# Two late v units, ordered row reloads and shorter GpSimd pieces in a one-core language-model layer

### What does this kernel compute?

```python
h = embed(x) * 16                       # four tables, projected to 256 channels
u = layernorm(h)
x1 = u @ w1.T + b1                      # "x1 units"
xc = silu(depthwise_conv3(x1))
y  = scan(xc, sigmoid(A), B, C) + D*xc  # linear in time: per channel a 128x128 Toeplitz product
v  = silu(u @ v1.T + c1)                # "v units"
h  = h + (y * v) @ w2.T + b2
f  = layernorm(h)
shared = (silu(f @ sw1 + sb1) * (f @ sw3 + sb3)) @ sw2 + sb2
out = sum over 2 experts of (gelu(f @ w1[e] + b1[e]) @ w2[e] + b2[e]) / 2
return h + (shared + out) / 2           # a token's experts follow from its index modulo 8
```

### What does the change do?

In the last group the projection order is x1 units (0, 2, 1, 3 by number), then v units; two of the v units (positions 6 and 7) are computed inside the sequence stage, behind rows 3 and 7. The sequence stage starts when two of the last group's four x parts are there instead of three; the other two are turned behind row 0. The two parts of a reloaded row have a semaphore each, and a part is issued only when the part three ahead of it has landed; the h load of slot 0 goes ahead of the last row, the first_row load and the weight pieces behind it. GpSimd's addition to h_in (1024 columns) becomes four of 256, each with its own signal; the ex_lo subtraction becomes two of 512; the bias of h row 1 is added behind the first zc_lo of slot 1. In the last slot ScalarE takes hid_hi of unit 6 ahead of the activation of unit 7. y_sb is laid out by channel half, and two weight tiles change place in memory, so that the late units' operands are not written over.

```diff
--- before.py
+++ after.py
@@ -62,6 +62,26 @@
 PROJ = [(X1, 0), (X1, 1), (V, 0), (X1, 2), (V, 1), (X1, 3), (V, 2), (V, 3)]
 X1_AT = [PROJ.index((X1, g)) for g in range(4)]
 
+LAST_PROJ = [(X1, 0), (X1, 2), (X1, 1), (X1, 3), (V, 0), (V, 2), (V, 1), (V, 3)]
+LATE_V = {3: 6, 7: 7}
+
+
+def is_last(i):
+    return isinstance(i, int) and i == GROUPS - 1
+
+
+def projection(i, at):
+    return (LAST_PROJ if is_last(i) else PROJ)[at]
+
+
+def x1_at(i, n):
+    return n if is_last(i) else X1_AT[n]
+
+
+def x1_part(i, n):
+    g = projection(i, x1_at(i, n))[1]
+    return g // 2, g % 2
+
 
 def slot_of(r):
     return 3 * r % RES
...
@@ -222,6 +242,7 @@
     x_hi_done = sem("x_hi_done")
     x_lo_done = sem("x_lo_done")
     toep_in = [sem(f"toep_in{s}") for s in range(TRING)]
+    reload_in = [[sem(f"reload_in{q}_{h}") for h in range(2)] for q in range(TRING, NQ)]
     ssm_done = sem("ssm_done")
     y_low = sem("y_low")
     y_done = sem("y_done")
@@ -286,11 +307,13 @@
             if there(back):
                 out_.append((name, i - back if back else i, index))
 
-        def behind(name, r, lag, positions=range(RES)):
-
-            at = (r - 3 - lag) % RES
+        def behind(name, r, lag, x1=False):
+
+            at, back = (r - 3 - lag) % RES, 1 if r >= 3 + lag else 2
+            group = i - back if isinstance(i, int) else None
+            positions = [x1_at(group, n) for n in range(4)] if x1 else range(RES)
             if at in positions:
-                add(name, 1 if r >= 3 + lag else 2, positions.index(at))
+                add(name, back, positions.index(at))
 
         first = isinstance(i, int) and i == 0
         second = isinstance(i, int) and i == 1
...
                 add("hn", 1, 2 + r // 2)
                 add("hn_lo", 1, 2 + r // 2)
-            behind("x", r, 3, X1_AT)
-            behind("silu", r, 2, X1_AT)
+            x_behind = isinstance(i, int) and i == GROUPS and r >= 6
+            if not x_behind and r != 6:
+                behind("x", r, 3, True)
+            behind("silu", r, 2, True)
             add("mm", 2, 5 + r) if r < 3 else add("mm", 1, r - 3)
+            if x_behind:
+                behind("x", r, 3, True)
         return out_
 
     def need_hn(eng, i, r):
@@ -376,11 +405,14 @@
         v = t[:, bass.ds(i & 1, 1), :, :].rearrange("c o h (p r) -> c (o h) p r", r=RES)
         return v[:, :, :, 2 * pair:2 * pair + 2]
 
-    def x_bank():
-        return XP[:, :].rearrange("u (b c) -> u c b", b=4)
-
-    def x_at(t, i, u):
-        k, half = u // 2, u % 2
+    def turn_bank(i, n):
+        return HNP if is_last(i) and n == 3 else XP
+
+    def x_bank(i, n):
+        return turn_bank(i, n)[:, :].rearrange("u (b c) -> u c b", b=4)
+
+    def x_at(t, i, n):
+        k, half = x1_part(i, n)
         return t[:, half * P:(half + 1) * P, bass.ds(8 * i + 4 * k, 4)]
 
     def toep(q):
@@ -393,8 +425,8 @@
         return v[:, :, w, :]
 
     def y_at(q, bank):
-        first = q * CH + bank * CH // 2
-        return y_sb[:, :, first:first + CH // 2]
+        first = q % (NQ // 2) * CH + bank * CH // 2
+        return y_sb[:, 1 - q // (NQ // 2), :, first:first + CH // 2]
 
     def yt_bank(u):
 
@@ -453,11 +485,24 @@
             src = bass.AP(kernel_rows.tensor, q * PAIRS * 2 * YLEN + 2 * (h * HALF + t),
                           [[2, HALF], [2 * YLEN, PAIRS], [1, 2 * (SEQ - t)]])
             dst = toep(q)[h::2, :, t:, :, :].rearrange("p j t c w -> p j (t c w)").bitcast(F32)
-            sp.dma_start(dst, src).then_inc(toep_in[q % TRING], 16)
+            sp.dma_start(dst, src).then_inc(toep_in[q] if q < TRING else reload_in[q - TRING][h], 16)
 
         def toep_load(q):
 
-            toep_part(q, 0, HALF if q >= TRING else 0)
+            toep_part(q, 0, 0)
+            toep_part(q, 1, 0)
+
+        def reloaded(q, h):
+            sp.wait_ge(reload_in[q - TRING][h], 16)
+
+        def reload(q):
+
+            sp.wait_ge(ssm_done, 2 * (q - TRING + 1))
+            if q >= TRING + 2:
+                reloaded(q - 2, 1)
+            toep_part(q, 0, HALF)
+            if q > TRING:
+                reloaded(q - 1, 0)
             toep_part(q, 1, 0)
 
         def piece_in(n):
@@ -504,12 +549,14 @@
         sp.wait_ge(mm_done, 8 * last)
         toep_load(8)
         toep_load(9)
-        for q in range(TRING, NQ):
-            sp.wait_ge(ssm_done, 2 * (q - TRING + 1))
-            toep_load(q)
-            if q == TRING:
-                sp.wait_ge(mm_done, 8 * GROUPS)
-                sp.dma_start(first_row[:, :, :], bass.AP(rows.tensor, 0, [[0, P], [D, 1], [1, D]])).then_inc(first_row_in, 16)
+        for q in range(TRING, NQ - 1):
+            reload(q)
+        sp.wait_ge(mm_done, 8 * GROUPS)
+        sp.dma_start(first_row[:, :, :], bass.AP(rows.tensor, 0, [[0, P], [D, 1], [1, D]])).then_inc(first_row_in, 16)
+        sp.wait_ge(ssm_done, 2 * (TRING - 3))
+        reloaded(NQ - 3, 1)
+        h_load(0, 0)
+        reload(NQ - 1)
 
         def store(e, par):
 
@@ -523,10 +570,12 @@
             sp.wait_ge(w_lo_done[PIECES[n][5]], PIECES[n][6])
 
 
-        sp.wait_ge(ssm_done, 2 * (TRING - 3))
-        h_load(0, 0)
-        for n in range(1, 4):
-            piece_in(n)
+        sp.wait_ge(h_back[0], 16)
+        piece_in(1)
+        reloaded(NQ - 1, 1)
+        piece_in(2)
+        sp.wait_ge(piece_sem[1], 16)
+        piece_in(3)
         sp.wait_ge(bias_step, BIAS_STEPS)
...
@@ -698,8 +747,10 @@
             need(pool, ex_in[par], 16 * times - 16, half_set)
             nc.gpsimd.tensor_copy(ex_hi[to][:, :, :], stage[:, 2 * par:2 * par + 2, :]).then_inc(ex_hi_done, 1)
             need(pool, ex_hi_done, n - 1, half_set)
-            nc.gpsimd.tensor_tensor(ex_lo[to][:, :, :], stage[:, 2 * par:2 * par + 2, :], f32(ex_hi[to][:, :, :]),
-                                    ALU.subtract).then_inc(ex_done, 1)
+            for k in range(2):
+                last = nc.gpsimd.tensor_tensor(ex_lo[to][:, k, :], stage[:, 2 * par + k, :], f32(ex_hi[to][:, k, :]),
+                                               ALU.subtract)
+            last.then_inc(ex_done, 1)
             need(pool, ex_done, n - 1, half_set)
 
         def mixer_lo(e, g):
@@ -718,6 +769,8 @@
         def mixer_1():
 
             mixer_lo(1, 0)
+            for g in range(GROUPS):
+                add_w2_bias(1, 1, g)
             mixer_lo(1, 1)
             pool.wait_ge(w_lo_done[0], 2)
             expert_in(2, 0)
@@ -727,11 +780,15 @@
             power_step(GROUPS + 1, 1, eps2_done, rstd2_done)
             mixer_bias(0, 0, 0)
             mixer_lo(1, 3)
-            for g in range(2, GROUPS):
-                power_step(GROUPS + g, g, eps2_done, rstd2_done)
-                mixer_bias(0, 0, g - 1)
-            mixer_bias(0, 0, GROUPS - 1)
-            add_w2_bias(0, 2)
+            add_w2_bias(0, 2, 0)
+            mixer_bias(0, 0, 1)
+            add_w2_bias(0, 2, 1)
+            power_step(GROUPS + 2, 2, eps2_done, rstd2_done)
+            mixer_bias(0, 0, 2)
+            add_w2_bias(0, 2, 2)
+            mixer_bias(0, 0, 3)
+            power_step(GROUPS + 3, 3, eps2_done, rstd2_done)
+            add_w2_bias(0, 2, 3)
             for g in range(GROUPS):
                 mixer_bias(1, 1, g)
 
@@ -741,17 +798,19 @@
             mixer_lo(e, 1)
             for g in range(GROUPS):
                 power_step(GROUPS * e + g, g, eps2_done, rstd2_done)
-                if g == GROUPS - 1 and times is not None:
-                    add_w2_bias(1 - par, times)
                 mixer_bias(e, par, g)
                 if g + 2 < GROUPS:
                     mixer_lo(e, g + 2)
-
-        def add_w2_bias(par, times, row=w2_bias):
-
-            need(pool, h_back[par], 16 * times, half_set)
-            at = h_in[:, par, :, :]
-            nc.gpsimd.tensor_tensor(at, at, row[:, :, :].broadcast_to([P, GROUPS, D]), ALU.add).then_inc(h_biased, 1)
+                if times is not None and g >= 2:
+                    add_w2_bias(1 - par, times, 2 * g - 4)
+                    add_w2_bias(1 - par, times, 2 * g - 3)
+
+        def add_w2_bias(par, times, g, row=w2_bias):
+
+            if g == 0:
+                need(pool, h_back[par], 16 * times, half_set)
+            at = h_in[:, par, g, :]
+            nc.gpsimd.tensor_tensor(at, at, row[:, 0, :], ALU.add).then_inc(h_biased, 1)
 
         def slot(e, par, times, load=True, bias=True):
 
@@ -765,8 +824,9 @@
             expert_split(e + 2, par, times)
 
         pool.wait_ge(first_row_in, 16)
-        add_w2_bias(0, 1, first_row)
-        pool.wait_ge(h_biased, 1)
+        for g in range(GROUPS):
+            add_w2_bias(0, 1, g, first_row)
+        pool.wait_ge(h_biased, GROUPS)
         piece_lo(1)
         for g in range(GROUPS):
             mixer_lo(0, g)
@@ -774,7 +834,6 @@
             power_step(g, g, eps2_done, rstd2_done)
         pool.wait_ge(rows_in, 48)
         pool.wait_ge(h2n_done, GROUPS)
-        add_w2_bias(1, 1)
         slot(0, 0, 2)
```

(105 more changed lines are left out.)

### Where does the old version spend its time?

How to read it: one execution, slowest core, us unless ns; L and a number is a source line. 1 busy time by engine, 2 the same in 40 slices (tenths; PEclk the granted TensorE clock), 3 DMA queues, 4 the chain that set the end, 5 groups by cost and what they waited for, 6 DMA issues and landing times.

```text
span 433.4 us, 8419 instructions
## 1 busy us (share of the span) xinstructions
PE 402.3 (93%) x2895; PEld 354.6 (82%) x2895; DVE 276.6 (64%) x609; ACT 243.7 (56%) x438; POOL 209.6 (48%) x234
## 2 busy tenths in 40 slices
PE   2979899899998988998999999999999999998996
PEld 2978788788678866887988888888898898897885
DVE  6866998889756688964654654654655555555333
ACT  4677878778886346633535536536436436435442
POOL 6776988821009176567346346336436445433000
PEclk9998999999999899998999999999999999999999
DMA  4351121299958981101301301301301301100101
GB/s 113 114 177 56 54 63 53 70 298 305 301 159 239 241 322 52 51 0 50 99 0 50 97 2 48 97 0 48 97 1 48 97 0 49 48 0 0 50 0 50
DMA packets 32924, 39.01 MB, mean 90 GB/s; under 512 B 3477, under 2 KB 29171, under 8 KB 32768
## 3 DMA queue, kind: packets, MB, share of 16 engines
q1 hardware_dynamic: 29760, 33.12, 24.8%
q0 software_dynamic: 3136, 5.52, 4.4%
HBM read 34.69 MB, written 8.65 MB: 100 GB/s over the span
## 4 chain that ended last, share of the span: by engine, by line
PE 52%; DVE 6%; ACT 2%; issue 0%; DVEq 0%; ACTq 0%
PE ps L1205 17%; PE ps L1206 17%; PE ps L1207 17%; DVE hid_lo L1142 3%; PE ps L1327 1%; DVE act_out L1136 1%; DVE sw_lo L1087 1%; ACT act_out L893 1%; DVE h2n L1030 1%; DVE h2nT_lo L1129 1%; ACT hid_hi L906 0%; DVE o_sb L1157 0%; ACT act_out L897 0%; ACT h2nT_hi L887 0%; DVEq L72 0%
## 5 line engine op out<-in xcount | busy, mean ns | idle before, releaser
L1142 DVE SCALAR_TENSOR_TENSOR hid_lo<-act_out,hid_hi 128x512 fp32r<-128x512 f32 x64 | 56.8, 889 | 55.9 <-ACT hid_hi L906 55.9
L893 ACT ACTIVATE act_out<-ps,vec 128x512 f32<-128x512 f32 x32 | 22.1, 689 | 89.5 <-PE ps L1207 89.5
L1136 DVE SCALAR_TENSOR_TENSOR act_out<-ps,vec,act_out 128x512 f32<-128x512 f32 x32 | 24.0, 750 | 52.3 <-ACT act_out L893 52.3
L715 POOL TENSOR_TENSOR h_sb<-h_sb,bias_e 128x256 f32<-128x256 f32 x32 | 24.9, 781 | 53.6 <-DVE h2n L1030 53.6
L1205 PE MATMUL ps<-h2nT_hi,sw_hi 128*128 128x512 f32 x128 | 50.1, 391 | 0.5 <-DVE sw_lo L1087 0.5
L1207 PE MATMUL ps<-h2nT_hi,sw_lo 128*128 128x512 f32 x128 | 50.0, 391 | 0.0
L1206 PE MATMUL ps<-h2nT_lo,sw_hi 128*128 128x512 f32 x128 | 50.0, 391 | 0.0
L708 POOL TENSOR_TENSOR zc_lo<-v_sb,zc_hi 128x256 fp32r<-128x256 f32 x32 | 29.4, 921 | 35.7 <-ACT zc_hi L883 35.7
L897 ACT ACTIVATE act_out<-ps,vec 128x512 f32<-128x512 f32 x32 | 22.1, 689 | 39.7 <-PE ps L1207 39.4
L575 POOL DMA_INDIRECT cat<-table_dram,x_ids x32 | 35.9, 1123 | 8.5 <-issue 5.9
L906 ACT ACTIVATE hid_hi<-act_out 128x512 fp32r<-128x512 f32 x64 | 39.7, 622 | 0.0
(11 more groups left out here) (136 smaller groups left out, 1262.9 us busy)
## 6 DMA issues: line engine op xcount, KB each, us to landing
toep_l<-kernel_rows_dram SPq DMA_DIRECT2D x14, 512.0 KB, 7.4
toep_r<-kernel_rows_dram SPq DMA_DIRECT2D x12, 512.0 KB, 7.7
h_rows_dram<-h_ring SPq DMA_DIRECT2D x32, 128.0 KB, 1.8
h_in<-h_rows_dram SPq DMA_DIRECT2D x8, 512.0 KB, 4.5
stage<-w_e_dram POOLq DMA_DIRECT2D x7, 512.0 KB, 3.7
out_dram<-o_sb SPq DMA_DIRECT2D x7, 512.0 KB, 3.2
bias_e<-rows_dram SPq DMA_DIRECT2D x1, 1024.0 KB
toep_r<-kernel_rows_dram SPq DMA_DIRECT2D x4, 256.0 KB, 6.2
```

Source lines behind the costliest of these rows:

```text
L715: nc.gpsimd.tensor_tensor(at, at, bias_e[:, bass.ds(e, 1), :].rearrange("p o c -> p (o c)"), ALU.add).then_inc(h2_biased, 1)
L893: nc.scalar.activation(act_out[:, n % 4, :], ps[bank][:, :], ACT.Silu, bias=vec[:, C_SB1 + j:C_SB1 + j + 1]).then_inc(act_done, 1)
L1136: nc.vector.scalar_tensor_tensor(act_out[:, n % 4, :], ps[bank + 1][:, :], vec[:, C_SB3 + j:C_SB3 + j + 1], act_out[:, n % 4, :], ALU.add, ...
L1142: nc.vector.scalar_tensor_tensor(hid_lo[:, n % 4, :], act_out[:, n % 4, :], 0.5 if kind == SHARED else 0.25, f32(hid_hi[:, n % 4, :]), ALU ...
```

### What were the times without the change?

| | |
|---|---|
| time, median of 3 | 433.99 us (433.41 to 436.34) |
| the profiled execution | 435.05 us, its span 433.4 us |
| TensorE busy | 402.3 us, 93% of the span |
| VectorE, ScalarE, GpSimd busy | 276.6, 243.7, 209.6 us |
| granted TensorE clock, mean | 0.988 of full |
| DMA | 39.01 MB, mean 90 GB/s |
| toep_l, toep_r rows: issue to landing, median | 512 KB: 7.4 and 7.7 us; 256 KB into toep_r: 6.2 us |

### Faster or slower?

The kernel now needs 2.4% less time.

| | before | after |
|---|---|---|
| time, median (6 executions each) | 434.51 us (433.41 to 436.34) | 424.57 us (422.73 to 425.59) |
| ratio | | 0.976, 95% interval 0.9728 to 0.9792 |
| the profiled execution, its span | 435.05, 433.4 us | 423.62, 421.9 us |
| TensorE busy | 402.3 us, 93% | 398.5 us, 94% |
| granted TensorE clock, mean | 0.988 | 0.996 |

The lines of after that answer to the earlier trace rows, the timeline of TensorE: the sequence stage starts 6.6 us earlier (121.82), and its last y turns start 4.9 us earlier (150.65). The line between them is the start of row 15, behind the longest wait of the stage.

The account below looks back on a forecast made before the run. The prediction took the sequence stage as bound by TensorE and row reloads, the steady slots by TensorE. Gains of 3 + 1.5 + 1.3 + 0.5 = 6.3 us from 433.99 gave 427.7 us, between 423 and 432.

Parts of the forecast that it names:

- the steady slots are TensorE-bound and give nothing: Steady slots: TensorE bounds them, so shorter GpSimd pieces gain nothing there.
- shorter GpSimd operations: Slot 0: additions over 1024 columns stretch VectorE; shorter pieces, with row 1's bias moved, return 1.5 us.
- the sw_lo: VectorE beside GpSimd additions: four sw_lo take 4.26 us, stretched; given as grounds for the 1.5 us in slot 0.
- The sequence stage: Sequence stage, bound by TensorE work and row reloads: about 3 us gained, ending at 152.5 us.
- a start 2 us earlier: Start of the sequence stage: 2 us earlier, not 3, as ScalarE must evacuate four x1 units in succession.
- reloads done in 18.5 us: Row reloads in the stage: 4.6 MB of rows and 0.6 MB of others at 282 GB/s, from 128 to 147.
- TensorE setting the end: End of the sequence stage: 26 us of PE work from 126.5 ends at 152.5, behind the reloads' 147.
- an earlier h load: The h load, issued earlier, frees GpSimd for 0.5 us more.
- the forecast 3.5: Up to slot 0: 3 us from the sequence stage and 0.5 us from the earlier h load.
- 4.7 us of the stage before as waiting for rows: Stage of the kernel before: 27.1 us, some 22.4 of it TensorE's work, the other 4.7 waiting for reloaded rows.
- strongest rival: Reloads: twelve parts at 2.6 us each end at 159, stage 5 us later, about 436 us; slower overall given 0.05.
- The last slot: Last slot: hid_hi of unit 6 no longer stands behind the activation of unit 7, about 1.3 us gained.

### Why was the prediction right in direction and short in size?

The kernel went from 434.51 to 424.57 us, 9.9 us; forecast were 427.7 us (423 to 432) and a gain of 6.3 us. The time lies in the range, but one term was far too small and two were right only in sum.

**The main cause is the length of GpSimd's operations.** With all of them whole again and at their old places, everything else as after, the kernel took 429.33 us: 4.8 of the 9.9 us by the times, 5.3 by the ratios to the kernel before (0.9883 against 0.976). VectorE's hid_lo (0.68 us alone) does not run to its end beside a GpSimd addition or subtraction that started before it; it ends 0.55 us after that one has ended. Four cases show it, all in slot 1. In the kernel before, an h_in addition ended at 227.53 + 2.40 = 229.93 us and hid_lo at 229.45 + 1.03 = 230.48. With ex_lo alone whole, it ended at 229.51 and hid_lo at 230.06. With the additions alone whole, 227.82 and 228.36. In the kernel after, the first half of ex_lo ended at 228.42 and hid_lo at 228.98. Over the traces of the two kernels and the six runs, hid_lo started behind a running GpSimd operation 143 times and ended 0.50 to 0.63 us after it in 141; in the other two GpSimd had begun its next operation before hid_lo ended. How long hid_lo is held depends on where it meets the operation: in slot 1 a whole ex_lo held it up by 1.2 us (1.89 us for 0.68), a half by 0.1 us. TensorE waits for what follows: in each of the five steady slots of before it stood 0.23 to 0.37 us for h2nT_lo, the low part of the next slot's turned input, which VectorE makes behind hid_lo (1.5 us in all), in the kernel after nowhere in them. The Trainium skill, "SBUF — State Buffer", section "Who interferes with whom", says the second to come is blocked until the first has finished, when VectorE reads two SBUF inputs beside a GpSimd operation that reads SBUF; hid_lo has two such inputs, and the trace agrees, with the 0.55 us.

**The step that failed: "the steady slots are TensorE-bound and give nothing".** TensorE was busy for 31.75 of 32 us in a steady slot (262 to 294 us in before), which looks like no slack to win. But the chain of waits before ran through hid_lo and h2nT_lo once in each slot. Five steady slots went from 161.06 to 158.89 us, and back to 161.02 with GpSimd's changes undone. The forecast gave shorter GpSimd operations 1.5 us, all of it in slot 0; measured by undoing them it was 2.5 us in slot 0, 2.1 in five steady slots and 1.1 behind them, where TensorE's wait of 1.16 us for a hid_lo of 2.82 us fell away.

In slot 0 the forecast argued from the sw_lo, four of which took 4.26 us. All six took 5.5 us before and 6.1 after, because the additions for row 1 still run beside them (4.63 us for four pieces at 167.68). But the first two, the ones that TensorE waited for (0.50 us), went from 3.12 to 1.28 us, and that wait is gone. Slot 0 gained more through the hid_lo in front of the last h2nT_lo (2.37 to 0.71 us): TensorE's wait for that h2nT_lo fell from 1.98 to 0.33 us. A wait of 0.43 us for a hid_lo came new. Behind the 1.98 us TensorE had run at half clock from 198.8 to 202.1 us, in the kernel after it did not. That part, about half of these 3.3 us by estimate, was not in the forecast; the undone kernel had the wait (1.96 us) without the half clock, so that it comes from the GpSimd changes is not shown.

Both shortenings are needed. With ex_lo alone whole the kernel took about as long (429.51 us, ratio 0.987) as with everything whole (429.33, 0.9883); with the additions alone whole it took 427.83 us (0.9832): one long operation per slot is enough to delay a hid_lo that TensorE needs, and a second adds little. Place counts as well as length: ex_lo alone whole started 23.1 us behind slot 0's store instead of 22.1 in before, met hid_lo for longer, and made five steady slots 1.5 us longer than before. Pieces at the old places were not tried.

**The sequence stage: the sum was near, the reasons were not.** Forecast was a start 2 us earlier, reloads done in 18.5 us, TensorE setting the end, 3 us gained. The start came 6.6 us earlier. Without the late v units the stage started at 124.53 instead of 121.82 us, 2.7 us later. With one VectorE operation of the first stage put back behind the next row, it started at 123.83, 2.0 us later; the prediction did not price this order: TensorE had waited 2.57 us for a VectorE operation (hnT) at 31.16 us and then run at half clock to 34.9. Four other kernels, with nothing changed ahead of the stage, started it at 122.34 to 122.60 us, so both sizes may be too large by 0.5 to 0.8 us. At least 1.9 us were not isolated. The reloads took 25.4 us from first issue to row 15, not 18.5, so the rows set the end: TensorE waited 2.93 us ahead of row 15 and then ran at half clock from 150.4 to 153.8 us. The stage thus grew by 1.7 us, where 1 us less had been forecast, and the stretch behind it by 0.6, where an earlier h load was to give 0.5 us; that load was issued 4.1 us earlier (139.35 against 143.46), less than the 6.6 us by which the stage itself started earlier, and no run shows what it is worth. What is left, 4.3 us up to slot 0, is close to the forecast 3.5 by errors that cancel.

The forecast also read 4.7 us of the stage before as waiting for rows. TensorE's three waits there were 1.58, 1.01 and 0.96 us, 3.6 in all; behind the first the granted clock stood at half from 140.8 to 144.1 us, which costs some 1.6 us by estimate (half of these 3.3 us).

**The limit of three parts in flight does cost, as the forecast feared, but less.** The forecast named as its strongest rival that three parts in flight leave the DMA engines unfilled, for a time of 436 us. Without the two waits that hold a part back the kernel took 421.93 us; the reloads moved 246 instead of 233 GB/s, TensorE's wait fell from 2.9 to 0.9 us, the half clock went, and slot 0 began 1.7 us earlier. From the first issue to row 15 it took 23.5 us without the limit, 25.4 with it and 24.1 in before, which had no limit; that the stage started 6.6 us earlier hid the loss. By the ratios (0.9733 against 0.976, overlapping intervals) the size is not settled; the sign in the trace is.

**The last slot: right, a little too large.** From the end of unit 7's first products (424.62 before, 414.01 after) to the end of the span it took 8.8 and now 7.9 us: 0.9 us instead of 1.3. hid_hi of unit 6 now ends before the activation of unit 7 starts, and TensorE's 0.60 us wait ahead of unit 6 is gone. This part was not undone by itself, but with all GpSimd changes undone the stretch from slot 5's store to the last was still 0.8 us shorter than before (56.23 against 57.05 us).

What stays open: how the 4.3 us ahead of the slots divide. Taking back the late units or the order in the first stage alone costs 0.5 and 0.6 us by the medians, 1.7 and 1.5 by the ratios (0.9798 and 0.9794), whose intervals overlap that of the kernel after; slot 0 began 0.8 and 1.2 us later. That is less than at the start of the stage, as the reloads then took less time from their first issue to row 15 (23.8 and 25.0 us instead of 25.4); both together were not tried.

### What carries over to other kernels?

A share of 99% busy is not proof that a steady stage has nothing to win: look for the same short wait once in every round of the chain, and multiply. When GpSimd and VectorE work side by side, compare the end of a stretched VectorE operation with the end of the GpSimd operation before it; if the distance is constant, cut GpSimd's operations, all of them, since here one long one was enough to give nearly all of the gain back. A limit on transfers in flight has to be tested by taking it away, and a start that is made earlier pays only down to the next transfer that sets the end.

### What did the runs show of the hardware?

Waits of TensorE can cost more than their length here. In the kernel before the granted clock stood at half (1.2 GHz) for 3.3 to 3.4 us behind waits of 2.57 us at 31 us, 1.58 us at 140 us and 1.98 us at 198 us; so it did behind 2.21 us at 30 us with the order in the first stage undone, and behind 2.93 us ahead of row 15 in the kernel after. With 0.66 us in the first stage of the kernel after, and 0.9 us in the stage without the limit on parts, it stayed at 2.4 GHz. The length of the wait alone does not decide it: behind 1.96 us in slot 0 with all GpSimd changes undone (194 to 200 us), and behind 1.55 us in slot 0 with the additions alone whole (169 to 177 us), the clock stayed at 2.4 GHz.

Three reload parts in flight (256 and 512 KB) did not fill the DMA engines: 0.88 busy and 233 GB/s over the reloads, against 0.94 and 246 GB/s without the limit (0.91 and 249 GB/s in the kernel before, where other loads ran among them). The forecast had taken 282 GB/s, the rate of a stretch in which other loads ran too.
